# Two count buffers, later refills from an unfolded matrix and earlier row-tile requests in a fused graph network, feed-forward and attention kernel

## The chip, the cores and the metric

The kernel runs on one core of one Trainium2 chip. The core has five engines that run their own instruction streams and meet only at semaphores: TensorE (PE, matrix products into PSUM), VectorE (DVE) and ScalarE (ACT) for elementwise work, GpSimd (POOL), and SyncE (SP), which here only issues DMAs. ACT and POOL issue DMAs too, each on a queue of its own. The metric is the device time of one execution, in microseconds (us); less is better.

## The reference

A residual stream `x` of 1250 nodes by 1024 features passes four blocks: a two-layer mean-aggregating graph network, a feed-forward layer whose complex matrix is unfolded from two small tensor-train cores, a graph attention layer and a mixture of experts. The change lies in the first two, and in the projection that opens the third:

```python
def _sage_layer(h, edge_src, edge_dst, deg_inv, W_self, W_neigh, b):
    msg = h[edge_src]
    agg = jax.ops.segment_sum(msg, edge_dst, num_segments=h.shape[0])
    mean = agg * deg_inv[:, None]
    return h @ W_self + mean @ W_neigh + b

h = jax.nn.relu(_sage_layer(x, ..., W_self0, W_neigh0, b0))
out = _sage_layer(h, ..., W_self1, W_neigh1, b1)

W_real = _unfold_tt(G1_R, G2_R)
W_imag = _unfold_tt(G1_I, G2_I)
out_real = x_real @ W_real.T - x_imag @ W_imag.T + bias_real
out_imag = x_real @ W_imag.T + x_imag @ W_real.T + bias_imag

x = x + _L0_gnn_ref(_layernorm(x), src, dst, ...)
x = x + _L0_ffn_ref(_layernorm(x)[None], ...)[0]
h = _layernorm(x) @ W
```

## The kernel before

The nodes are cut into T = 10 tiles of 125 rows, the features into K = 8 slices of 128. The edges are turned into a matrix of counts (how often node s sends to node d), so that the aggregation is a dense product with it. Every fp32 operand is split into a high part (`wh`, `gh`, the first half of `xt`) and a low part (`wl`, `gl`, the second half), and a product is the sum of two or three matmuls of these parts.

The dense block has five stages on the same buffers, in this order: `self0` (class `Aggregate`), `neigh1` (`Project`), `self1` (`Aggregate`), `ffn` (`Project`, the complex projection) and `att_h` (`Project`). Each engine runs its method of each stage in turn (`dense_phase`); a stage hands over to the next in the middle of its last tile, where the methods named `..._tail`, `own_last` and `products_last` interleave the two.

**An aggregation tile.** PE forms `agg` = counts times `gh` and `gl` (L338 and L339, 2 halves x 10 source tiles x 2 = 40 matmuls), then `own` = `xt` times the stage's weights (L345 to L347, 48 matmuls). ACT scales `agg` into `mean` (L275), POOL adds the bias (in `self1` also the residual rows `x_own`, L240 and L243), DVE adds `own` and `mean` into `y` (L300). SP loads the next tile's counts into the one buffer `counts` as soon as PE has read the old one (`agg_ready`, L51), the next `xt` as soon as `own` is done (L194), `x_own` (L202), and stores `y` (L206).

**A projection tile.** SP loads a row tile into `dense_x` (L470), in `ffn` DVE normalises it (L671 statistics, POOL L511 and L513, DVE L687), PE transposes it (`turn`, L773), ACT and DVE split it into the halves of `xt` (L617, L700 or L702), PE multiplies (L782 to L784). In `neigh1` the result goes to `gh` (ACT, L625) and `gl` (DVE, L726), and `xt` goes to DRAM for `self1` (L474). In `ffn` POOL adds the bias to the row tile (L522, `biased_ready`), DVE adds the product (L714) and ACT stores it (L632).

**Weights.** A stage's eight 512 KB slices come through four buffers, `dense_raw`. ACT converts slice k to `wh` (L128), DVE subtracts for `wl` (L142), and after conversion k ACT waits for split k - 1 and reloads that buffer with the slice four further on (`refill`, L108), across stages. The slices of `ffn` come from `w_ffn` in DRAM, which POOL computes during `neigh1` (`unfold_all`, L589 to L599) in buffers that lie over `bias_row`, `x_own`, `mean` and `y`; `unfold_stored` counts its stores. During `self1`, ACT waits for all of these stores ahead of conversion 5 (K // 2 + 1):

```python
for k in range(K - 1):
    if self.before is not None and k == K // 2 + 1:
        act.wait_ge(self.before.unfold_stored, 64 * (H // 128))
    self.w.convert(act, k)
if self.before is not None:
    self.before.scalar_tail(act)
```

`scalar_tail` and DVE's `vector_tail` make `gh` and `gl` of the last `neigh1` tile, behind seven conversions or splits of `self1`. PE's first aggregation of `self1` needs that `gl` for its tenth source tile.

The order on each engine is that of the code; there is no scheduler. The end of `Aggregate.sync` before the change:

```python
loads_of(T - 1, False)
for t in range(2):
    self.after.load(sp, t, t, 0)
store(T - 2)
store(T - 1)
```

## Time and profile before

| | |
|---|---|
| median of 3 runs | 1807.09 us (1807.05 to 1808.42) |
| the profiled execution | 1803.21 us, of which its span is 1801.5 us |
| PE busy | 1584.1 us, 88% of the span |
| PE weight loads | 1294.0 us, 72% |
| DVE, POOL, ACT busy | 760.9 us (42%), 438.8 us (24%), 407.3 us (23%) |
| DMA | 226.00 MB, 125 GB/s over the span |
| mean granted TensorE clock | 0.947 of full speed |

Times within the profile are counted from the span's start. "Busy" is time with an instruction under way; consecutive matmuls overlap, so a matmul's own duration is longer than the distance to the next one. `<-` in brackets behind an idle time names what ended it: an engine and the instruction whose semaphore came last, or a DMA. SPq and ACTq are the instructions by which SP and ACT issue DMAs. The granted clock is 1.00 at 2.4 GHz and 0.50 at 1.2 GHz.

### The profile page before, as it was taken

Reading aid. Unit: us, or ns where it says so; the run is one execution under the profiler, and the core shown is the slowest. Engines: PE = TensorE matmul, PEld = TensorE weight load, DVE = VectorE, ACT = ScalarE, POOL = GpSimd, SP = SyncE. Lnnn points to the kernel's source line nnn. Section 1 sums busy time; section 2 is a strip of 40 time slices with the busy share of each in tenths; the row PEclk is TensorE's granted clock in tenths of the full one; section 3 lists DMA queues with packets and bytes.
Section 4 is the critical chain, followed back from the end, with each engine's and each line's share of the span. In section 5 each row is a group of like instructions: output and inputs, shape, how many; then the busy total and the mean of one; then the engine's idle time right before and its main releaser. Section 6 shows DMA issues by size and latency. Waiting matters only on the chain. (4 is left out here: it accounts for less than half of the span.)

```text
span 1801.5 us, 24047 instructions
## 1 busy us (share of the span) xinstructions
PE 1584.1 (88%) x7651; PEld 1294.0 (72%) x7652; DVE 760.9 (42%) x1331; ACT 407.3 (23%) x635; POOL 438.8 (24%) x487
## 2 busy tenths in 40 slices
PE   1999999699999989999889999598983399979996
PEld 0676676577777867777668878477762299979995
DVE  7766664200023231000534565478775533353311
ACT  2112211200012121000200211123333044553421
POOL 5000000011114672223322100123333133342322
PEclk9999999899999999999989999799995599999998
DMA  3233332632236444333432310112224175786433
GB/s 122 98 104 95 113 98 81 228 111 101 107 137 232 186 165 146 144 128 131 172 126 86 117 53 31 63 59 109 109 101 151 65 223 147 206 238 190 93 70 81
DMA packets 62882, 226.00 MB, mean 125 GB/s; under 512 B 17403, under 2 KB 18171, under 8 KB 60663
## 3 DMA queue, kind: packets, MB, share of 16 engines
q1 hardware_dynamic: 44832, 159.43, 25.1%
q0 software_dynamic: 9888, 35.67, 8.2%
q10 hardware_dynamic: 8116, 30.29, 5.1%
q8 instruction: 28, 0.46, 0.1%
q14 instruction: 18, 0.15, 0.0%
HBM read 148.40 MB, written 76.98 MB: 125 GB/s over the span
## 5 line engine op out<-in xcount | busy, mean ns | idle before, releaser
L782 PE MATMUL dense_own<-wh,dense_xt 128*125 128x512 f32 x480 | 192.9, 402 | 2.9 <-issue 1.8
L784 PE MATMUL dense_own<-wh,dense_xt 128*125 128x512 f32 x480 | 190.3, 396 | 0.0
L783 PE MATMUL dense_own<-wl,dense_xt 128*125 128x512 f32 x480 | 189.7, 395 | 0.0
L338 PE MATMUL dense_agg<-gh,counts 125*125 125x512 f32 x400 | 160.9, 402 | 22.5 <-DVE gl L726 12.3
L300 DVE TENSOR_TENSOR dense_y<-dense_own,dense_mean 125x512 f32<-125x512 f32 x40 | 25.8, 686 | 326.5 <-PE dense_own L347 326.1
L339 PE MATMUL dense_agg<-gl,counts 125*125 125x512 f32 x400 | 159.7, 399 | 0.0
L1332 PE MATMUL neigh_counted<-graph_hot_src,graph_hot_dst 128*125 128x416 f16 (+1 forms) x612 | 123.2, 356 | 13.9 <-DVE graph_hot_src L1274 13.9
L345 PE MATMUL dense_own<-wh,dense_xt 128*125 128x512 f32 x320 | 127.3, 398 | 4.3 <-DVE wl L142 4.3
L347 PE MATMUL dense_own<-wh,dense_xt 128*125 128x512 f32 x320 | 127.0, 397 | 0.0
L346 PE MATMUL dense_own<-wl,dense_xt 128*125 128x512 f32 x320 | 126.4, 395 | 0.0
L1332 PEld LDWEIGHTS neigh_counted<-graph_hot_src,graph_hot_dst 128*125 128x125 f16 x612 | 76.4, 139 | 59.9 <-DVE graph_hot_src L1274 41.9
L1274 DVE TENSOR_SCALAR graph_hot_src<-graph_node,graph_src 128x1250 f16<-128x1250 f16 x204 | 117.3, 575 | 0.0
L782 PEld LDWEIGHTS dense_own<-wh,dense_xt 128*125 128x125 f32 x480 | 89.5, 186 | 25.0 <-issue 2.2
L338 PEld LDWEIGHTS dense_agg<-gh,counts 125*125 125x125 f32 x400 | 75.7, 189 | 42.9 <-DVE gl L726 12.7
L784 PEld LDWEIGHTS dense_own<-wh,dense_xt 128*125 128x125 f32 x480 | 89.4, 186 | 23.1
L783 PEld LDWEIGHTS dense_own<-wl,dense_xt 128*125 128x125 f32 x480 | 89.5, 186 | 21.6
L1716 PE MATMUL att_acc<-gh,att_ph 125*125 125x512 f32 x200 | 82.8, 414 | 14.0 <-DVE att_pl L1641 14.0
L275 ACT ACTIVATE dense_mean<-dense_agg,dense_dinv 125x512 f32<-125x512 f32 x36 | 22.8, 684 | 307.2 <-PE dense_agg L339 305.1
L339 PEld LDWEIGHTS dense_agg<-gl,counts 125*125 125x125 f32 x400 | 75.4, 188 | 19.2
L1272 DVE TENSOR_SCALAR graph_hot_dst<-graph_node,graph_dst 128x125 f16 (+1 forms) x204 | 59.9, 294 | 55.4 <-PE neigh_counted L1332 40.9
L1717 PE MATMUL att_acc<-gl,att_ph 125*125 125x512 f32 x200 | 81.2, 406 | 0.0
L1718 PE MATMUL att_acc<-gh,att_pl 125*125 125x512 f32 x200 | 80.7, 404 | 0.0
(306 smaller groups left out, 3273.0 us busy)
## 6 DMA issues: line engine op xcount, KB each, us to landing
dense_xt<-xt SPq DMA_DIRECT2D x20, 1000.0 KB, 5.0
expert_up_raw<-in_gate_up_t SPq DMA_DIRECT2D x16, 1056.0 KB, 5.1
counts<-counts_by_src SPq DMA_DIRECT2D x20, 610.4 KB
xt<-neigh_xt SPq DMA_DIRECT2D x10, 1000.0 KB, 10.2
xt<-dense_xt SPq DMA_DIRECT2D x10, 1000.0 KB, 8.8
dense_x<-x SPq DMA_DIRECT2D x20, 500.0 KB
dense_raw<-in_w_self ACTq DMA_DIRECT2D x16, 512.0 KB
expert_down_raw<-in_down_t SPq DMA_DIRECT2D x16, 512.0 KB, 6.4
```

The costliest lines, as they stand in the source:

```text
L338: pe.matmul(d.agg[u][j][0:P, :], d.counts[:, k, :], d.gh[0:P, k, cols], start=k == 0, stop=False)
L339: ins = pe.matmul(d.agg[u][j][0:P, :], d.counts[:, k, :], d.gl[0:P, k, cols], start=False, stop=k == T - 1)
L345: pe.matmul(d.own[u][j][0:P, :], xt[:, 0, k, :], d.wh[:, k, cols], start=k == 0, stop=False)
L346: pe.matmul(d.own[u][j][0:P, :], xt[:, 0, k, :], d.wl[:, k, cols], start=False, stop=False)
L347: return pe.matmul(d.own[u][j][0:P, :], xt[:, 1, k, :], d.wh[:, k, cols], start=False, stop=k == K - 1)
L782: pe.matmul(d.own[u][j][0:P, :], d.xt[u][:, 0, k, :], d.wh[:, k, cols], start=k == 0, stop=False)
L783: pe.matmul(d.own[u][j][0:P, :], d.xt[u][:, 0, k, :], d.wl[:, k, cols], start=False, stop=False)
L784: return pe.matmul(d.own[u][j][0:P, :], d.xt[u][:, 1, k, :], d.wh[:, k, cols], start=False, stop=k == K - 1)
L1274: dve.tensor_scalar(hot_src[h][:, :], graph.node[:, :], graph.src[:, bass.ds(c * TILES + h, 1)], None, ALU.is_equal).then_inc(hot_ready, 1)
L1332: mm = pe.matmul(counted[0:P, j, 0:n], hot_dst[h][:, :], hot_src[h][:, at:at + n], start=False, stop=False)
L1716: pe.matmul(acc[u][j][0:P, :], ph[u][:, k, :], gh[0:P, k, cols], start=k == 0, stop=False)
L1717: pe.matmul(acc[u][j][0:P, :], ph[u][:, k, :], gl[0:P, k, cols], start=False, stop=False)
```

## The change

There are three edits, all in the dense block.

- **Two count buffers.** `counts` becomes a pair; the second lies over the first buffer of `xt` (`xt[0]`), which only projections use. Tile t uses buffer t % 2, with a semaphore for each. The counts of tile 1 are requested at the start of an aggregation, ahead of the first `xt`; from then on tile t + 1 is requested when tile t - 1 has been read.
- **Refills from the unfolded matrix.** ACT's wait for `unfold_stored` ahead of conversion 5 goes. In `self1` the four refills that read `w_ffn` are no longer issued behind the conversions; ACT waits for the unfolded matrix after all conversions, ahead of the first scaling, and issues one refill behind the scaling of each of the tiles 0 to 3.
- **Row tiles requested sooner.** SP requests row tiles 0 and 1 of the following projection behind the store of tile T - 4 (tile 6) in place of behind the loads of the last tile, and row tile 2 ahead of the last `y` store in place of behind it.

```diff
+        self.counts = [counts, Map(nc, local.at, "dense")("counts", [P, T, P], F32R)]
...
+        self.next_unfolded = index + 1 == d.UNFOLDED
...
         act.activation(d.wh[:, k, :], d.raw[:, n % d.SLOTS, :], ACT.Copy).then_inc(self.high, 1)
-        if k:
+        if k and not (self.next_unfolded and k > K - d.SLOTS):
             self.refill(act, k - 1)
...
+    def store(self, sp, t):
+        sp.wait_ge(self.y_ready, 2 * t + 2)
+        sp.dma_start(node_rows(self.out, t), d.y[:, :]).then_inc(self.y_stored, 16)
...
             if not first:
-                sp.wait_ge(self.agg_ready, 2 * t)
-                load_counts(sp, d.counts, self.counts_by_src, self.counts_loaded, t)
+                if not isinstance(t, int) or t + 1 < T:
+                    sp.wait_ge(self.agg_ready, 2 * t)
+                    load_counts(sp, d.counts[u], self.counts_by_src, self.counts_loaded[u], t + 1)
                 sp.wait_ge(self.own_ready, 2 * t)
...
+            if first:
+                load_counts(sp, d.counts[1], self.counts_by_src, self.counts_loaded[1], 1)
             sp.dma_start(d.xt[1][:, :, :, :].bitcast(F32),
...
         loads_of(0, True)
-        with sp.Fori(1, T - 1) as t:
+        loads_of(1, False)
+        store(0)
+        with sp.Fori(1, T // 2 - 1) as pair:
+            for side in range(2):
+                loads_of(pair * 2 + side, False, 1 - side)
+                store(pair * 2 + (side - 1))
+        for t in range(2):
+            self.after.load(sp, t, t, 0)
+        for t in range(T - 2, T):
             loads_of(t, False)
             store(t - 1)
-        loads_of(T - 1, False)
-        for t in range(2):
-            self.after.load(sp, t, t, 0)
-        store(T - 2)
-        store(T - 1)
...
         for k in range(K - 1):
-            if self.before is not None and k == K // 2 + 1:
-
-                act.wait_ge(self.before.unfold_stored, 64 * (H // 128))
             self.w.convert(act, k)
...
-        self.w.refill(act, K - 1)
+        if not self.w.next_unfolded:
+            self.w.refill(act, K - 1)
...
-        with act.Fori(0, T // 2 - 1) as pair:
+        if self.w.next_unfolded:
+
+            act.wait_ge(self.before.unfold_stored, 64 * (H // 128))
+        for t in range(4):
+            scale(t, t % 2)
+            if self.w.next_unfolded:
+                self.w.refill(act, K - d.SLOTS + t)
+        with act.Fori(2, T // 2 - 1) as pair:
...
-                self.before.out_stored(sp, T - 3)
+                self.before.out_stored(sp, T - 4)
...
             self.before.out_stored(sp, T - 2)
-            step(0, 0)
+            self.load(sp, 2, 0, 1)
+            self.before.store(sp, T - 1)
+            if self.xt_out is not None:
+                self.store_xt(sp, 0, 0)
             step(0, 1)
```

ACT at the start of `self1`, from conversion 4 to the first two scalings, before (L128 is the conversion, L108 the request of a slice, L625 `gh` of the last `neigh1` tile):

```order
L128 ACTIVATE wh<-dense_raw 128x1024 [waits neigh1_w_used,dense_raw_loaded0]
L108 DMA dense_raw<-in_w_self 128x1024 [waits self1_w_low]
L128 ACTIVATE wh<-dense_raw 128x1024 [waits neigh1_w_used,dense_raw_loaded1,neigh1_unfold_stored]
L108 DMA dense_raw<-w_ffn 128x1024 [waits self1_w_low]
L128 ACTIVATE wh<-dense_raw 128x1024 [waits neigh1_w_used,dense_raw_loaded2]
L108 DMA dense_raw<-w_ffn 128x1024 [waits self1_w_low]
L625 ACTIVATE gh<-dense_own 125x512 [waits neigh1_acc_ready] x2
L128 ACTIVATE wh<-dense_raw 128x1024 [waits neigh1_acc_ready,dense_raw_loaded3]
L108 DMA dense_raw<-w_ffn 128x1024 [waits self1_w_low] x2
```

And after, the same place (L133, L111 and L646 are the same three lines, L286 the scaling):

```order
L133 ACTIVATE wh<-dense_raw 128x1024 [waits neigh1_w_used,dense_raw_loaded0]
L111 DMA dense_raw<-in_w_self 128x1024 [waits self1_w_low]
L133 ACTIVATE wh<-dense_raw 128x1024 [waits neigh1_w_used,dense_raw_loaded1]
L133 ACTIVATE wh<-dense_raw 128x1024 [waits neigh1_w_used,dense_raw_loaded2]
L646 ACTIVATE gh<-dense_own 125x512 [waits neigh1_acc_ready] x2
L133 ACTIVATE wh<-dense_raw 128x1024 [waits neigh1_acc_ready,dense_raw_loaded3]
L286 ACTIVATE dense_mean_2290<-dense_agg,dense_dinv 125x512 [waits self1_agg_ready,self1_y_ready,neigh1_unfold_stored]
L286 ACTIVATE dense_mean_2291<-dense_agg,dense_dinv 125x512
L111 DMA dense_raw<-w_ffn 128x1024 [waits self1_w_low]
```

Conversions 5 and 6 and `gh` no longer stand behind `neigh1_unfold_stored`; the first scaling does, and the requests of `w_ffn` follow the scalings.

SP from the last tile of `self1` into `ffn`, before (L470 is the load of a row tile, L206 the store of `y`):

```order
L51 DMA counts<-counts_by_src 125x1250 [waits self1_agg_ready]
L194 DMA dense_xt_2297<-xt 128x2000 [waits self1_own_ready]
L202 DMA dense_x_own<-in_x 125x1024 [waits self1_mean_ready]
L470 DMA dense_x_2298<-x 125x1024 [waits self1_y_stored]
L470 DMA dense_x_2299<-x 125x1024 [waits self1_y_stored]
L206 DMA x<-dense_y 125x1024 [waits self1_y_ready] x2
L470 DMA dense_x_2298<-x 125x1024 [waits ffn_biased_ready,ffn_turned_ready,self1_y_stored]
L470 DMA dense_x_2299<-x 125x1024 [waits ffn_biased_ready,ffn_turned_ready]
```

And after, from behind the loop over the tiles 2 to 7 (L488, L187, L207 and L215 are the row tile, the store, `xt` and `x_own`):

```order
L488 DMA dense_x_2299<-x 125x1024 [waits self1_y_stored]
L488 DMA dense_x_2300<-x 125x1024 [waits self1_y_stored]
L51 DMA dense_counts<-counts_by_src 125x1250 [waits self1_agg_ready]
L207 DMA dense_xt_2298<-xt 128x2000 [waits self1_own_ready]
L215 DMA dense_x_own<-in_x 125x1024 [waits self1_mean_ready]
L187 DMA x<-dense_y 125x1024 [waits self1_y_ready]
L207 DMA dense_xt_2298<-xt 128x2000 [waits self1_own_ready]
L215 DMA dense_x_own<-in_x 125x1024 [waits self1_mean_ready]
L187 DMA x<-dense_y 125x1024 [waits self1_y_ready]
L488 DMA dense_x_2299<-x 125x1024 [waits ffn_biased_ready,ffn_turned_ready,self1_y_stored]
L187 DMA x<-dense_y 125x1024 [waits self1_y_ready]
L488 DMA dense_x_2300<-x 125x1024 [waits ffn_biased_ready,ffn_turned_ready]
```

Row tiles 0 and 1 moved ahead of the loads of the tiles 8 and 9, row tile 2 ahead of the last store.

SP at the start of `self1`, before:

```order
L194 DMA dense_xt_2297<-xt 128x2000 [waits neigh1_acc_ready,neigh1_xt_stored1,neigh1_xt_stored0]
L202 DMA dense_x_own<-in_x 125x1024 [waits neigh1_unfold_stored]
L209 UNCONDITIONAL_BRANCH
L209 ISA
L51 ISA [waits self1_agg_ready]
```

And after:

```order
L51 DMA dense_counts<-counts_by_src 125x1250 [waits neigh1_acc_ready,neigh1_xt_stored1,neigh1_xt_stored0]
L207 DMA dense_xt_2298<-xt 128x2000
L215 DMA dense_x_own<-in_x 125x1024 [waits neigh1_unfold_stored]
L51 DMA counts<-counts_by_src 125x1250 [waits self1_agg_ready]
L207 DMA dense_xt_2298<-xt 128x2000 [waits self1_own_ready]
L215 DMA dense_x_own<-in_x 125x1024 [waits self1_mean_ready]
```

A counts load (of tile 1) stands ahead of the first `xt`; the start of `self0` reads the same but for the waits.

## Rows read from the trace of the kernel before

**Rows 1.** Window, loop of `self1`: length, busy of PE PEld DVE ACT POOL, clock, DMA, GB/s

```profile
710.00:860.00 150.00, 150.00 (x645) 119.52 (x645) 9.02 (x14) 8.87 (x14) 37.28 (x24) 1.00 0.35 130
```

**Rows 2.** Timeline of PE: start, us, line, operation, count, idle time before and releaser

```profile
352.31 0.74 PE L345 MATMUL dense_own<-wh,dense_xt 128*125 128x512 f32 x1 [4.35 <-DVE wl L142]
561.50 1.07 PE L773 MATMUL dense_agg<-dense_ident,dense_x 125*128 125x125 f32 x8 [1.68 <-DMA dense_x<-h]
679.96 0.79 PE L338 MATMUL dense_agg<-gh,counts 125*125 125x512 f32 x1 [12.25 <-DVE gl L726]
879.92 1.07 PE L773 MATMUL dense_agg<-dense_ident,dense_ffn_xn 125*128 125x125 f32 x8 [2.95 <-DVE dense_ffn_xn L687]
888.39 0.47 PE L782 MATMUL dense_own<-wh,dense_xt 128*125 128x512 f32 x1 [1.81 <-issue]
899.28 1.07 PE L773 MATMUL dense_agg<-dense_ident,dense_ffn_xn 125*128 125x125 f32 x8 [2.29 <-DVE dense_ffn_xn L687]
916.75 1.93 PE L773 MATMUL dense_agg<-dense_ident,dense_ffn_xn 125*128 125x125 f32 x8 [8.07 <-DVE dense_ffn_xn L687]
```

**Rows 3.** Windows behind three of these waits, columns as in rows 1

```profile
680.00:683.20 3.20, 3.20 (x8) 2.50 (x9) 1.73 (x2) 0.61 (x1) 0.00 (x0) 0.50 0.96 256
878.00:882.00 4.00, 2.08 (x14) 1.84 (x14) 4.00 (x2) 0.00 (x0) 3.92 (x3) 1.00 0.31 129
916.70:922.20 5.50, 5.45 (x17) 4.66 (x18) 3.85 (x8) 1.07 (x2) 2.37 (x1) 0.50 0.20 60
```

**Rows 4.** Timeline of DVE, start of `self1`: splits, `gl`, the first `y`

```profile
654.98 10.34 DVE L142 TENSOR_TENSOR wl<-dense_raw,wh 128x1024 fp32r<-128x1024 f32 x5 [1.14 <-ACT wh L128]
676.94 2.36 DVE L142 TENSOR_TENSOR wl<-dense_raw,wh 128x1024 fp32r<-128x1024 f32 x2 [11.63 <-ACT wh L128]
679.22 1.28 DVE L726 TENSOR_TENSOR gl<-dense_own,gh 125x512 fp32r<-125x512 f32 x2
698.24 1.29 DVE L300 TENSOR_TENSOR dense_y<-dense_own,dense_mean 125x512 f32<-125x512 f32 x2 [16.37 <-PE dense_own L347]
```

**Rows 5.** Timeline of ACT, start of `self1`: conversions and slice requests

```profile
656.87 0.34 ACTq L108 DMA_DIRECT2D dense_raw<-in_w_self  x1
661.43 0.34 ACTq L108 DMA_DIRECT2D dense_raw<-in_w_self  x1
661.87 1.06 ACT L128 ACTIVATE wh<-dense_raw 128x1024 fp32r<-128x1024 f32 x1 [1.82 <-DVE wl L142]
663.66 0.34 ACTq L108 DMA_DIRECT2D dense_raw<-in_w_self  x1
675.86 1.06 ACT L128 ACTIVATE wh<-dense_raw 128x1024 fp32r<-128x1024 f32 x1 [12.93 <-DMA w_ffn<-unfold_minus]
```

**Rows 6.** Timeline of SP, end of `self1`: requests of row tiles

```profile
862.85 0.73 SPq L470 DMA_DIRECT2D dense_x<-x  x2
901.98 18.94 SPq L470 DMA_DIRECT2D dense_x<-x  x3
```

**Rows 7.** Timeline of DVE and POOL, start of `ffn`

```profile
874.56 1.29 DVE L671 BATCH_NORM_STATS2 dense_stats<-dense_x 125x6 f32<-125x512 f32 x2 [11.12 <-DMA dense_x<-x]
877.04 2.83 DVE L687 TENSOR_SCALAR dense_ffn_xn<-dense_x,dense_moments,dense_rstd 125x1024 f32<-125x1024 f32 x1 [0.95 <-POOL dense_rstd L513]
913.42 1.29 DVE L671 BATCH_NORM_STATS2 dense_stats<-dense_x 125x6 f32<-125x512 f32 x2 [10.70 <-DMA dense_x<-x]
889.64 2.39 POOL L522 TENSOR_TENSOR dense_ffn_biased<-dense_x,dense_ffn_bias_row 125x1024 f32<-125x1024 f32 x1 [5.85 <-DMA dense_ffn_bias_row<-in_ffn_bias]
```

**Rows 8.** First `xt` of `self1`: request, issue to landing, and a window with counts alone

```profile
663.61 0.35 SPq L194 DMA_DIRECT2D dense_xt<-xt  x1
...
dense_xt<-xt SPq DMA_DIRECT2D x1, 1000.0 KB, 8.6
...
710.00:714.00 4.00, 4.00 (x18) 3.17 (x18) 0.00 (x0) 0.00 (x0) 2.71 (x3) 1.00 0.32 133
```

**Rows 9.** Timeline of ACT, weight slices in the first tile of `self0`

```profile
349.95 1.06 ACT L128 ACTIVATE wh<-dense_raw 128x1024 fp32r<-128x1024 f32 x1 [5.72 <-DMA dense_raw<-in_w_self]
```

More of the change, by code:

```diff
@@ L178, in turned_free, with loads_of @@
         eng.wait_ge(self.mean_scaled, 2 * (T - 1))
+    def store(self, sp, t):
+        sp.wait_ge(self.y_ready, 2 * t + 2)
+        sp.dma_start(node_rows(self.out, t), self.d.y[:, :]).then_inc(self.y_stored, 16)
     def sync(self, sp):
         d = self.d
-        def loads_of(t, first):
+        def loads_of(t, first, side=None):
+            u = (t + 1) % 2 if isinstance(t, int) else side
             if not first:
-                sp.wait_ge(self.agg_ready, 2 * t)
-                load_counts(sp, d.counts, self.counts_by_src, self.counts_loaded, t)
+                if not isinstance(t, int) or t + 1 < T:
+                    sp.wait_ge(self.agg_ready, 2 * t)
+                    load_counts(sp, d.counts[u], self.counts_by_src, self.counts_loaded[u], t + 1)
                 sp.wait_ge(self.own_ready, 2 * t)
-            elif self.before is not None:
-                for u in range(2):
-                    sp.wait_ge(self.before.xt_stored[u], 16 * (T // 2))
-                sp.wait_ge(self.before.acc_ready, 2 * T)
+            else:
+                if self.before is not None:
+                    for i in range(2):
+                        sp.wait_ge(self.before.xt_stored[i], 16 * (T // 2))
+                    sp.wait_ge(self.before.acc_ready, 2 * T)
+            if first:
+                load_counts(sp, d.counts[1], self.counts_by_src, self.counts_loaded[1], 1)
             sp.dma_start(d.xt[1][:, :, :, :].bitcast(F32),
@@ L2412, in gnn_ffn_gnn_moe_kernel @@
     scores = place("scores", [P, T, 2], F32, HANDED_AT)
-    counts_loaded = [nc.alloc_semaphore(f"counts_loaded{i}") for i in range(2)]
+    counts_loaded = [[nc.alloc_semaphore(f"counts_loaded{i}{u}") for u in range(2)] for i in range(2)]
     def clear_semaphores(before):
```

21 lines of the change are left out of this document (10 added, 11 removed).

## The prediction

> **What bounds the kernel now.** I read the table of engine times first: TensorE (PE) is busy 88% of the span, the next engine 42%. So the question is where PE stands still, and whether the edit reaches those places. The windows view answers for the steady loop of `self1`: 150.00 us busy in 150.00, 645 matmuls, 0.2326 us each [rows 1]. PE never waits for a counts tile there, so a second count buffer has nothing to give in the loop; a tile is 40 + 48 matmuls, 20.5 us. The timeline of PE then shows where it does wait. [rows 2] has every wait over 1.2 us from the block's first matmul to its last stage: 4.35 us in the first tile of `self0`, 1.68 in `neigh1`, 12.25 in the first tile of `self1`, and 2.95, 1.81, 2.29 and 8.07 within 40 us at the start of `ffn`. All lie where one stage hands over to the next, none in a loop. Behind the two longest the granted clock is at its lower level: 0.50 at 680.0 and at 916.7; behind the 2.95 us it stays 1.00 [rows 3].
>
> What ends each wait. **`self1`**: PE waits for `gl` of the last tile, which VectorE (DVE) makes behind seven weight splits. The first five end at 665.32, the sixth starts at 676.94 [rows 4]; its `wh` stood on ScalarE (ACT), which waited 12.93 us for the last store of the unfolded matrix [rows 5]. **`ffn`**: row tile 0 is requested at 862.85 and used at 874.56, 11.7 us later; row tile 2 is requested at 901.98, behind the store of the last `y`, and used at 913.42, 11.4 us later [rows 6, 7]. **`neigh1`**: PE waits for the load of row tile 2, which stands behind the same store.
>
> **The change part by part.** The sum is made on the profiled execution, 1803.21 us; the median of the runs is 3.88 higher, and the difference is carried over to 1807.09.
>
> *Unfold wait and refills, start of `self1`.* ACT no longer waits before conversion 5. It is free at 663.66 + 0.34 = 664.0. Slice 6 is asked for at 661.43; slice 4 took at most 5.0 us (656.87 to 661.87) [rows 5], so conversion 6 starts near 666.4. DVE, done with split 4 at 665.32, runs splits 5 and 6. How long? The five that ran while GpSimd (POOL) was unfolding took 10.34/5 = 2.07 us, the two after it 1.18 [rows 4]. Now these two run beside the unfolding as well, so I take 2.07: end 669.5, then `gl` at 1.28/2, PE on at 670.2 instead of 679.96: **-9.8** (by 1.18 it would be -11.5; if slice 6 needs 8 us, -7.5). The Trainium skill, GPSIMD Engine Reference, Key points, says that POOL shares its SBUF interfaces with DVE and collides with DVE instructions that read two SBUF inputs. The split is one of these and its two durations agree with the rule; by it the gain is the smaller one, without it 1.7 us more. The wait left is about 2.5 us, a length behind which the clock stayed up [rows 2, 3], so the eight matmuls at the low level get back 3.20 - 8 x 0.2326 = **-1.3**. The four refills go out one per tile, 0.33 us of ACT's queue each beside PE's work, for slices of the next stage: nothing. ACT's new place for the unfold wait ends at 675.9, PE's first sums at 670.2 + 22 x 0.2326 = 675.3, and the scaling behind it has a tile of time: nothing.
>
> *Counts of tile 1 ahead of the first `xt`.* In `self1` SP now sends 610.4 KB before the 1000 KB that PE needs for its own product. A counts load alone moves 133 GB/s at a DMA share of 0.32, so it takes 625,050/133,000 = 4.7 us on a third of the engines [rows 8]. `xt` landed 8.6 us after 663.61, at 672.2 [rows 8]; behind counts I put it at 676.9, against PE's 675.3: **+1.6**, between 0 (two thirds of the engines do not carry counts) and 4.7. In `self0` the same request goes ahead of `xt` while the weight slices load. PE's 4.35 us there are a wait for slice 6, for which ACT waits 5.72 us [rows 9]. The next counts load follows when it did before, so one more is in flight: 0 (slack hides it) to +4.7 (all of it); I take the middle, **+2.5**, since this row shows a stretch that DMA holds up already. The Trainium skill, DMA: Bandwidth & Descriptors, "Issuing engines are not separate DMA queues", states that transfers of all issuers run on the same 16 engines and interleave. By it SP's request does slow ACT's slices; if the queues were separate, this term would be 0. No row here separates the two.
>
> *Row tile 2, both projections.* SP asks for it before the last `y` store. In `neigh1` the request moves to when tile 0 is turned, 5.6 us before the first product: the **-1.7** goes, PE's own work is next. In `ffn` it also waits for POOL's first bias sum, now at 889.64 for 2.39 us [rows 7]; that comes earlier too, see below.
>
> *Row tiles 0 and 1 of both.* They are asked for over a tile sooner. In `ffn` the statistics then follow the `y` sum of tile 8 directly. The normalising step waits only for the last aggregate, which PE ends 24 matmuls before 879.92 - 2.95 = 877.0, so at 871.4, and by its 2.83 us [rows 7] it is done at 874.3. PE turns tile 0 at 877.0: **-2.95**. DVE's splits start 5.5 us sooner, ACT's refills too, so the **-1.8** of the first product (it waits for tile 0's lower half) goes as well. The second turn waits for a normalisation behind split 5, that is behind a slice's landing; this chain moves 5.5 to 6 us and PE 4.8, so about 1.4 of 2.29 stays: **-0.9**. POOL's last tile no longer stands behind late statistics; its bias sum ends 5 us sooner, at 887, so row tile 2 goes out at 887, by the 11.4 us of now it is there at 898.4, and by the 3.3 us from there to the turn now (913.42 to 916.75) it is ready at 901.7. PE wants it at 916.75 - 8.07 - 5.7 = 903.0: **-8.07**, with 1.3 us to spare. The low clock behind it goes: 5.45 us for 8 transposes (1.07) and 9 matmuls (2.09) leaves **-2.3**. Cover that thins: SP now stands at the store of tile 6, and two 500 KB loads go ahead of the counts of tile 9 and the `xt` of tile 8. PE has 40 x 0.2326 = 9.3 us of sums behind each `xt` request, so I cost this at 0, and at +2.4 per aggregation if `xt` took the 11.7 us of row tile 0.
>
> *Everything else* (two semaphores, unrolled SP and ACT loops, no counts load for a tile past the end) has PE work over it: 0.
>
> **Sum.** -9.8 - 1.3 + 1.6 + 2.5 - 1.7 - 2.95 - 1.8 - 0.9 - 8.07 - 2.3 = **-24.7**: 1803.2 to 1778.5 in a profile, 1807.1 to **1782.4** in the median. The best of each term (-11.5, -1.3, 0, 0, -1.7, -17.4 with all of `ffn`) is -32, 1775; the worst (-7.5, 0, +4.7, +4.7, 0, -10 with a second turn still late, +4.8 for `xt`) is -3, 1804; these do not all come together.
>
> **Rivals.** (a) *Only the `ffn` part holds.* A new wait, for `xt` or slice 6, takes the old one's place in `self1`, long enough that the clock falls: that place gives 4 in place of 9.5. Against it: slice 4 came in 5 us. 1807.1 - 19.2 = 1788. (b) *Only the `self1` part holds.* In `ffn` the weight slices and POOL, not the row tiles, set the pace: half of the 8.07 and the low clock stay. For it: POOL waits 5.85 us for its bias row before the sum that frees the request [rows 7]. 1807.1 - 18.4 = 1789. (c) *No change that counts:* all at their worst, 1804. POOL would have to hold `self1`: its mean of tile 0 comes late, and the `y` sum at 698.24 [rows 4] stays where it is. Against it: PE needs that `y` only at tile 2, at 670.2 + 5.1 + 11.2 + 9.3 + 11.2 = 707, so 9 us stand between. (d) *Slower: `xt` stands behind smaller transfers on SP's queue* at four places, the first tile and tile 8 of both aggregations. The price is one for one beyond the slack; it decides from 24.7/4 = 6.2 us each on top of my sum. The nearest row, 11.7 us for a load behind two others [rows 6, 7], gives 2.4 at tile 8 and 4.7 at a start, so it would have to be worse than anything seen; at 7 us each, 1810.
>
> **How the numbers follow.** Forecast 0.66 (its own range 1775 to 1787), (a) 0.13, (b) 0.13, (c) 0.04, (d) 0.04. The likeliest gives 1782.4; the range 1774 to 1793 takes in the forecast, (a), (b) and part of the bounds. A measurement of this kernel can tell about 0.2%, 3.6 us. Faster by more: forecast, (a) and (b), 0.92; within: 0.04; slower: 0.04.
>
> **What would show it.** In the profile after: PE's wait in the first tile of `self1` near 2.5 us in place of 12.25, ACT's conversion 5 without a wait, the clock at 1.00 behind it; the 8.07 and 2.95 absent from PE's waits in `ffn`, and no low clock there; the wait in the first tile of `self0` at 6 to 7 us in place of 4.35; the loops still without idle time. Wrong would be a wait of PE for `xt` over 3 us at any place, a longer tile in the loops, or a wait of over 2 us at the third turn in `ffn`.

## The result and the profile after

| | before | after |
|---|---|---|
| median of 4 runs each | 1807.07 us (1803.33 to 1808.42) | 1785.40 us (1785.17 to 1785.49) |
| ratio of the medians | | 0.9883 (95%: 0.9866 to 0.9900) |
| the profiled execution, its span | 1803.21, 1801.5 us | 1785.33, 1783.7 us |
| mean granted clock | 0.947 | 0.950 |

The change saves 21.7 us in the medians and 17.9 us between the two profiled executions. A second measurement on another chip, beside its own runs of the kernel before, gave 1786.65 against 1804.94 us, a ratio of 0.9902 (0.9881 to 0.9923), 18.3 us. The forecast was 24.7 us.

The timeline of PE after shows every wait over 1.2 us from the block's first matmul to the last stage. Columns are start, length in us, line, operation, and in brackets the idle time before it and what ended it. (L363 is the first of the three `own` products, L356 the first `agg` product, L794 the turn, L803 the projection's first product.)

```profile
345.71 0.79 PE L363 MATMUL dense_own<-wh,dense_xt 128*125 128x512 f32 x1 [6.70 <-DMA dense_xt<-xt]
356.88 0.50 PE L363 MATMUL dense_own<-wh,dense_xt 128*125 128x512 f32 x1 [1.29 <-DVE wl L147]
673.33 0.79 PE L356 MATMUL dense_agg<-gh,counts 125*125 125x512 f32 x1 [2.92 <-DVE gl L747]
848.07 0.49 PE L363 MATMUL dense_own<-wh,dense_xt 128*125 128x512 f32 x1 [2.83 <-DMA dense_xt<-xt]
891.03 1.07 PE L794 MATMUL dense_agg<-dense_ident,dense_ffn_xn 125*128 125x125 f32 x8 [1.85 <-DVE dense_ffn_xn L708]
1029.07 0.50 PE L803 MATMUL dense_own<-wh,dense_xt 128*125 128x512 f32 x1 [1.90 <-DVE dense_xt L723]
```

Beside [rows 2]: the 12.25 of `self1` is 2.92, the 1.68 of `neigh1` and the 2.95, 1.81 and 8.07 of `ffn` are gone, the second turn keeps 1.85 of 2.29. The 4.35 in the first tile of `self0` has become 6.70 + 1.29, and two waits are new: 2.83 for the `xt` of tile 8 of `self1`, and 1.90 at the start of `att_h`, where before has 1.11.

The same windows as in [rows 1, 3] (length, then busy time of PE, PEld, DVE, ACT, POOL, granted clock, DMA share, GB/s): the loop of `self1`, two stretches behind its first wait, and the stretch of the third turn in `ffn`.

```profile
710.00:860.00 150.00, 147.17 (x632) 116.95 (x631) 9.40 (x15) 8.88 (x14) 35.10 (x22) 1.00 0.38 139
673.30:676.50 3.20, 3.17 (x8) 2.48 (x9) 1.62 (x2) 1.06 (x1) 2.65 (x5) 0.50 0.39 151
676.50:680.00 3.50, 3.50 (x11) 2.76 (x10) 0.17 (x1) 0.00 (x0) 0.80 (x2) 0.61 0.82 310
897.60:903.10 5.50, 5.50 (x30) 4.52 (x29) 2.56 (x5) 1.07 (x2) 2.39 (x1) 1.00 0.31 118
```

The loop is full but for the 2.83 us of tile 8. Behind the 2.92 us in `self1` the clock is at its lower level, 13 matmuls long where it was 7 before. The third turn of `ffn` runs at the upper level, where [rows 3] has 0.50.

**The ledger.** For each stage I set the start of the same instruction of PE in the two traces side by side; a negative number is a gain. Block start -0.3; first tile of `self0` **+4.9**; start of `neigh1` **-1.9**; start of `self1` **-8.3**; tile 8 of `self1` **+3.1**; start of `ffn` **-16.5**; start of `att_h` **+0.8**; sum -18.3, of which -17.9 is left at the end. Between these places the shift stays within 0.15 us.

### The profile page after: what moved, and what is told of

The parts are those of the page before. It is cut to its first block and busy times, and to the rows that moved or that the text cites. A ratio compares the mean times of both kernels' runs of the same rounds, so it can differ in the third digit from the quotient of the medians.

```text
span 1783.7 us, 23970 instructions
## 1 busy us (share of the span) xinstructions
PE 1583.8 (89%) x7651; PEld 1293.6 (73%) x7652; DVE 763.6 (43%) x1331; ACT 407.3 (23%) x635; POOL 443.8 (25%) x487
## 5 line engine op out<-in xcount | busy, mean ns | idle before, releaser
L803 PE MATMUL dense_own<-wh,dense_xt 128*125 128x512 f32 x480 | 192.1, 400 | 1.9 <-DVE dense_xt L723 1.9
L363 PE MATMUL dense_own<-wh,dense_xt 128*125 128x512 f32 x320 | 128.3, 401 | 10.8 <-DMA dense_xt<-xt 9.5
L803 PEld LDWEIGHTS dense_own<-wh,dense_xt 128*125 128x125 f32 x480 | 89.0, 185 | 23.7 <-DVE dense_xt L723 2.3
L805 PEld LDWEIGHTS dense_own<-wh,dense_xt 128*125 128x125 f32 x480 | 89.0, 185 | 23.0
L356 PE MATMUL dense_agg<-gh,counts 125*125 125x512 f32 x200 | 82.1, 410 | 13.2 <-DVE dense_ident L323 10.3
L286 ACT ACTIVATE dense_mean<-dense_agg,dense_dinv 125x512 f32<-125x512 f32 x36 | 22.8, 685 | 305.6 <-PE dense_agg L357 297.1
L357 PE MATMUL dense_agg<-gl,counts 125*125 125x512 f32 x200 | 81.1, 406 | 0.0
L147 DVE TENSOR_TENSOR wl<-dense_raw,wh 128x1024 fp32r<-128x1024 f32 x40 | 59.2, 1504 | 50.6 <-ACT wh L133 50.3
L363 PEld LDWEIGHTS dense_own<-wh,dense_xt 128*125 128x125 f32 x320 | 60.0, 187 | 27.1 <-DMA dense_xt<-xt 10.4
```

The source lines that it names most:

```text
L356: pe.matmul(d.agg[u][j][0:P, :], d.counts[u][:, k, :], d.gh[0:P, k, cols], start=k == 0, stop=False)
L357: ins = pe.matmul(d.agg[u][j][0:P, :], d.counts[u][:, k, :], d.gl[0:P, k, cols], start=False, stop=k == T - 1)
L363: pe.matmul(d.own[u][j][0:P, :], xt[:, 0, k, :], d.wh[:, k, cols], start=k == 0, stop=False)
L803: pe.matmul(d.own[u][j][0:P, :], d.xt[u][:, 0, k, :], d.wh[:, k, cols], start=k == 0, stop=False)
L805: return pe.matmul(d.own[u][j][0:P, :], d.xt[u][:, 1, k, :], d.wh[:, k, cols], start=False, stop=k == K - 1)
```

## The experiments

Ratios are to the kernel before, run beside each kernel on the same chip, with 95% intervals. "Shift" is the start of the same PE instruction less that in the profile of before. L numbers in rows are those of the kernel named.

**Each edit alone.** First the two count buffers alone, made from the changed kernel (row tile 2 goes back behind the last `y` store too; cuts are marked by dots):

```diff
-        for t in range(2):
-            self.after.load(sp, t, t, 0)
-        for t in range(T - 2, T):
-            loads_of(t, False)
-            store(t - 1)
+        loads_of(T - 2, False)
+        store(T - 3)
+        loads_of(T - 1, False)
+        for t in range(2):
+            self.after.load(sp, t, t, 0)
+        store(T - 2)
+        store(T - 1)
...
-    UNFOLDED = 3
+    UNFOLDED = 99
...
+            if self.before is not None and k == K // 2 + 1:
+                act.wait_ge(self.before.unfold_stored, 64 * (H // 128))
             self.w.convert(act, k)
```

> The kernel before with the first edit alone: two count buffers, the counts of tile 1 ahead of the first xt. Theory (the losses at the start of self0 belong to this edit): PE's first product of self0 waits about 6.7 us for xt and the stage runs 4.7 us late from tile 1 on, as in the changed kernel; in self1 the old wait of about 12 us stays and hides the request; nothing in the loops. Sum +4 to +5 us against before. Rival (the second buffer pays something back in the loops, or the late start is not of this edit): within 1 us of before, first-tile wait of self0 near 4.4 us.

Measured: 1810.89 us, ratio 1.0041 (1.0027 to 1.0055): 7 us slower than before. The first tile of `self0` waits 6.52 us for `xt` and shifts by 5.4 us; nothing is gained in a loop. That is a little over the theory's 4 to 5 us; its profile (1814.16 us) loses 2.6 us more at the row tile in `neigh1`, where its requests are those of before (a wait of 2.71 us for 1.68, and a low clock), and 3.0 at the start of `self1` (15.55 for 12.25; see the kernel without the refills). Alone, the second buffer only costs.

Then the refills alone, on the kernel before with its one buffer:

```diff
-        if k:
+        if k and not (self.next_unfolded and k > K - d.SLOTS):
             self.refill(act, k - 1)
...
-            if self.before is not None and k == K // 2 + 1:
-                act.wait_ge(self.before.unfold_stored, 64 * (H // 128))
...
+        for t in range(4):
+            scale(t, t % 2)
+            if self.w.next_unfolded:
+                self.w.refill(act, K - d.SLOTS + t)
```

> The kernel before with the second edit alone: no unfold wait ahead of conversion 5 of self1, refills from the unfolded matrix one per tile. Theory: PE's wait at the start of self1 falls from 12.25 to 2.5 to 3.5 us, the clock still falls to 0.50 behind it for some 5 us, net 8 to 10 us less; nothing else moves. Rival (the xt of self1 or its slices become the gate once the wait is gone): the first product of self1 waits 2 us or more, net 4 to 6 us.

Measured: 1802.73 us (12 runs, 1791.77 to 1808.18), ratio 0.9985 (0.9965 to 1.0005): no difference that counts. In its profiled execution (1795.31 us) PE's wait at the start of `self1` is short:

```profile
674.68 0.50 PE L345 MATMUL dense_agg<-gh,counts 125*125 125x512 f32 x1 [1.91 <-DVE gl L733]
```

The shift goes from +5.1 to -5.3 there, 10.4 us, but not all of that is the edit's. In this execution the unfolded matrix is whole 2.7 us sooner than before (POOL goes on behind it at 673.44; before at 676.12), and PE comes 5.1 us later. With the old wait PE would have started about 2.7 us sooner than 679.96, at 677.3, so my estimate of the edit's worth in this profile is 2.6 us. Before it, 4.6 us are lost in `neigh1`, at the row tile that edit 3 brings forward (a wait of 3.92 us and a low clock behind it; the same wait is 1.68 and 2.71 us in the two other kernels with the old order). Why the median of its twelve runs shows 1 us and its profile 8 stays open; no other kernel here spreads so widely.

The row tiles alone:

```diff
+        with sp.Fori(1, T - 2) as t:
+            loads_of(t, False)
+            store(t - 1)
+        for t in range(2):
+            self.after.load(sp, t, t, 0)
+        for t in range(T - 2, T):
+            loads_of(t, False)
+            store(t - 1)
...
-            step(0, 0)
+            self.load(sp, 2, 0, 1)
+            self.before.store(sp, T - 1)
+            if self.xt_out is not None:
+                self.store_xt(sp, 0, 0)
```

> The kernel before with the third edit alone: row tiles 0 and 1 of the next projection behind the store of tile 6, row tile 2 ahead of the last store. Theory: ffn gains about 16.5 us, neigh1 about 1.9, and one wait of about 3 us for the xt of tile 8 of self1 is new; net -15 to -16 us. Rival (that wait comes of the two count buffers, because counts are then in flight with the row tiles): no wait at tile 8, net -18 to -19 us.

Measured: 1806.78 us, ratio 1.0016 (1.0002 to 1.0030), where my theory had a gain. PE's waits in its two aggregations, behind the row tiles:

```profile
507.83 0.79 PE L340 MATMUL dense_agg<-gh,counts 125*125 125x512 f32 x1 [4.76 <-DMA counts<-counts_by_src]
...
858.66 0.79 PE L340 MATMUL dense_agg<-gh,counts 125*125 125x512 f32 x1 [9.67 <-DMA counts<-counts_by_src]
```

`ffn` gains its 16.5 us, and `self0` and `self1` give back 7.4 and 12.7 (waits and low clock). With one buffer a counts load is requested when PE has read the old one, and two 500 KB row tiles ahead of it are more than the 48 `own` matmuls cover. So the second buffer is not idle capital: it is what edit 3 stands on.

**Edits 1 and 3 without the refills** show the same from the other side. The edit is the second and third part of the first diff (`UNFOLDED = 99` and the wait ahead of conversion 5), on the changed kernel.

> The changed kernel without the second edit: two count buffers and the early row tiles, the unfold wait ahead of conversion 5 as in the kernel before. Theory (the second buffer is what lets the row tiles be requested early): no wait for counts at tile 8 of either aggregation, where the third edit alone had 4.8 and 9.7 us; a wait of about 3 us for the xt of tile 8 of self1; ffn gains its 16 us; the 12 to 15 us wait at the start of self1 is back; 8 to 12 us less than before. Rival (the waits for counts were of the third edit's order on SP's queue alone): they stay, and the kernel is within 3 us of before.

Measured: 1795.57 us, ratio 0.9946 (0.9930 to 0.9962). The two edits, which alone cost 7 and 3 us, gain 9.4 together: PE waits for no counts in this kernel. DVE's splits and PE's wait at the start of `self1`:

```profile
659.18 8.33 DVE L147 TENSOR_TENSOR wl<-dense_raw,wh 128x1024 fp32r<-128x1024 f32 x4 [0.15 <-ACT wh L133]
683.86 2.36 DVE L147 TENSOR_TENSOR wl<-dense_raw,wh 128x1024 fp32r<-128x1024 f32 x2 [16.34 <-ACT wh L133]
...
686.87 0.79 PE L358 MATMUL dense_agg<-gh,counts 125*125 125x512 f32 x1 [16.34 <-DVE gl L749]
```

The wait is 4.1 us longer than the 12.25 of [rows 2]. The early row tile in `neigh1` does hold up the last `y` store there (556.22 instead of 548.00, of which 4.7 are the shift of `self0`), and the unfolding starts behind it. But most of that is made up again: the last stores of the matrix go out 2.2 us later than before (673.24 against 671.03), and PE itself is 2.8 us later. What is longer is their landing. POOL's idle time behind these stores, here, with the count buffers alone and with the row tiles alone:

```profile
683.03 0.54 POOL L235 DMA_DIRECT2D dense_bias_row<-in_bias  x1 [7.46 <-DMA w_ffn<-unfold_minus]
...
687.59 0.54 POOL L237 DMA_DIRECT2D dense_bias_row<-in_bias  x1 [10.15 <-DMA w_ffn<-unfold_minus]
...
683.83 0.54 POOL L224 DMA_DIRECT2D dense_bias_row<-in_bias  x1 [2.75 <-DMA w_ffn<-unfold_minus]
```

Before has 2.75 as well. So of the four kernels with the old wait, the two that send the counts of tile 1 ahead of the first `xt` of `self1` have late stores and waits of 16.34 and 15.55 us; the row tiles alone have 11.75. This is read from the rows; no run changes that request alone with the old wait in place, and behind edit 2 the same idle time is 3.26 to 8.01 us with the early counts and without. Edit 2 hides it: in the changed kernel the unfolded matrix comes 6 us later than before (682.04 against 675.86) and PE doesn't notice. Edit 2 is worth 9 us beside the others (1795.57 against 1786.65), against 1 alone.

**One buffer, edits 2 and 3**, with row tiles 0 and 1 behind the loads of tile 8, so that they stand in front of fewer loads:

```diff
+        loads_of(T - 2, False)
+        for t in range(2):
+            self.after.load(sp, t, t, 0)
+        store(T - 3)
+        loads_of(T - 1, False)
+        store(T - 2)
```

> One count buffer as in the kernel before, with the second and third edits, and row tiles 0 and 1 requested behind the loads of tile 8. Theory (the second count buffer serves only to carry the row tiles requested ahead of tile 8's loads; placed behind them they need none): no wait for counts or xt at tile 8 of either aggregation, the first tile of self0 as in the kernel before, the ffn gain whole; 7 to 8 us less than the changed kernel, 1777 to 1778.5. Rival (with one buffer the counts of tile 9 still stand behind the row tiles or the row tiles come too late): a wait of 3 to 10 us at tile 9 or at the first turn of ffn, 1783 or more.

Measured: 1793.67 us, ratio 0.9937 (0.9917 to 0.9957), 12 us under before; the rival holds, not the theory. The same kernel with two buffers (below) has 1780.20 beside it, so the buffer is worth 13.5 us here. `self0` is free of its cost (shift +0.5), but PE waits for counts twice in `self1`:

```profile
695.54 0.79 PE L348 MATMUL dense_agg<-gh,counts 125*125 125x512 f32 x1 [5.31 <-DMA counts<-counts_by_src]
868.71 0.79 PE L348 MATMUL dense_agg<-gh,counts 125*125 125x512 f32 x1 [6.55 <-DMA counts<-counts_by_src]
```

The first of these comes with edit 2. PE ends the sums of tile 0 at about 679, and the counts leave within 1 us of that, but PE has them only 15.6 us later. The loads that wait for the unfolded matrix go out at the same moment:

```profile
679.31 0.30 SPq L208 DMA_DIRECT2D dense_x_own<-in_x  x1
679.33 0.34 ACTq L109 DMA_DIRECT2D dense_raw<-w_ffn  x1
679.58 0.54 POOL L227 DMA_DIRECT2D dense_bias_row<-in_bias  x1 [4.61 <-DMA w_ffn<-unfold_minus]
679.95 0.29 SPq L51 DMA_DIRECT2D counts<-counts_by_src  x1
```

Before, `x_own` left at 675.85 and these counts at 687.12, and PE did not wait. That the counts land late because of the three loads ahead of them is read from these rows; no run moves those loads alone.

**The order of the first requests.** Counts of tile 1 behind the first `xt` in place of ahead of it:

```diff
-            if first:
-                load_counts(sp, d.counts[1], self.counts_by_src, self.counts_loaded[1], 1)
             sp.dma_start(d.xt[1][:, :, :, :].bitcast(F32),
                          self.xt_in[bass.ds(t, 1), :, :, :, :].rearrange("o p a k n -> (o p) a k n")).then_inc(self.xt_loaded, 16)
+            if first:
+                load_counts(sp, d.counts[1], self.counts_by_src, self.counts_loaded[1], 1)
```

> The changed kernel with the counts of tile 1 requested behind the first xt instead of ahead of it. Theory A (the order on SP's queue is what costs): the 6.7 us wait for xt in the first tile of self0 goes and 4 to 5 us come back, about 1781. Theory B (the weight slices pace the first tile, and they are slowed by the extra 610 KB in flight, whatever its place): PE waits for the slices instead, splits 3 to 7 end within 1.5 us of where they end in the changed kernel, and 0 to 2 us come back, 1783.5 to 1785.5.

Measured: 1784.76 us, ratio 0.9892 (0.9871 to 0.9914), the same as the changed kernel, as theory B has it. The wait for `xt` in `self0` is gone, and six for weight splits stand in its place; three of them:

```profile
342.24 0.50 PE L363 MATMUL dense_own<-wh,dense_xt 128*125 128x512 f32 x1 [1.85 <-DVE wl L147]
345.86 0.50 PE L363 MATMUL dense_own<-wh,dense_xt 128*125 128x512 f32 x1 [1.97 <-DVE wl L147]
...
352.52 0.49 PE L363 MATMUL dense_own<-wh,dense_xt 128*125 128x512 f32 x1 [1.93 <-DVE wl L147]
```

`self0` ends 0.3 us sooner than in the changed kernel. What costs there is the volume of one more load in a stretch that DMA sets, not the place in SP's queue. SP's counts slow ACT's slices: ACT waits 5.41 us ahead of its second conversion here and 5.44 in the changed kernel, 2.25 before. This tells shared from separate queues, and it agrees with the Trainium skill, DMA: Bandwidth & Descriptors, "Issuing engines are not separate DMA queues".

**Counts of tile 1 as late as before, with two buffers:**

```diff
-            if first:
-                load_counts(sp, d.counts[1], self.counts_by_src, self.counts_loaded[1], 1)
...
+                if isinstance(t, int) and t == 1:
+                    sp.wait_ge(self.agg_ready, 2 * t)
+                    load_counts(sp, d.counts[1], self.counts_by_src, self.counts_loaded[1], 1)
...
         loads_of(1, False)
+        load_counts(sp, d.counts[0], self.counts_by_src, self.counts_loaded[0], 2)
         store(0)
```

> The changed kernel, two count buffers kept, but the counts of tile 1 requested where the kernel before did it (once tile 0 has been aggregated) and those of tile 2 behind the loads of tile 1. Theory (the volume of DMA in flight beside the weight slices sets the first tile of self0, not the order on the queue): the first tile of self0 ends where it does in the kernel before, 4 to 5 us sooner than in the changed kernel, about 1781. Rival (four slices and one xt are slow by themselves): 0 to 1 us.

Measured: 1790.90 us, ratio 0.9916 (0.9895 to 0.9938). From the block's first matmul to the loop of `self0` this profile loses 2.6 us, the changed kernel's 4.9. One pair does not price the early request, though. The six profiles whose first requests are those of before lose 0.0 (before, which is the measure, and one buffer), 1.0 (refills alone), 1.1 (the four moves), 2.5 (row tiles alone) and 2.6 us there; the seven with the early counts lose 4.6 to 5.4. So the early request costs about 4 us, the difference of the means 5.1 and 1.2, and some 2 us are scatter between executions. The theory holds within that scatter. In `self1` the place of before is too late, as with one buffer; SP and then PE:

```profile
680.24 0.30 SPq L216 DMA_DIRECT2D dense_x_own<-in_x  x1
680.59 0.34 SPq L51 DMA_DIRECT2D dense_counts<-counts_by_src  x1
...
696.74 0.79 PE L358 MATMUL dense_agg<-gh,dense_counts 125*125 125x512 f32 x1 [6.78 <-DMA dense_counts<-counts_by_src]
```

The early request thus costs about 4 us in `self0` and saves 6.8 and a low clock in `self1`, where it goes out ahead of the unfold wait and of the loads that this wait lets go.

**Row tiles 0 and 1 behind the loads of tile 8**, all else as changed (the lines of the one-buffer diff above):

> The changed kernel with row tiles 0 and 1 of the next projection requested behind the loads of tile 8 instead of ahead of them, still a tile sooner than before the change. Theory (the xt of tile 8 lands late because two 500 KB loads stand ahead of it on SP's queue): PE's 2.83 us wait at tile 8 of self1 goes, ffn keeps its gain, 2.5 to 3 us less than the changed kernel, about 1782.5. Rival (the wait at tile 8 comes of the counts of tile 9, requested at the same time): it stays near 2.8 us, 1785.

Measured: 1780.20 us, ratio 0.9857 (0.9835 to 0.9879), 5 to 6 us under the medians of the changed kernel. PE has no wait at tile 8, which is the 3 us of the theory; where the other 2 to 3 come from, its profile (1783.28 us, the slowest of its four runs) doesn't show. The DMA view of the `xt` of tile 8 in the changed kernel (KB, us from issue to landing):

```profile
dense_xt<-xt SPq DMA_DIRECT2D x1, 1000.0 KB, 12.1
```

The same here:

```profile
dense_xt<-xt SPq DMA_DIRECT2D x1, 1000.0 KB, 4.9
```

What happened to it in the changed kernel is in the timeline of SP

```profile
829.05 0.66 SPq L488 DMA_DIRECT2D dense_x<-x  x2
829.75 0.34 SPq L51 DMA_DIRECT2D dense_counts<-counts_by_src  x1
835.93 0.35 SPq L207 DMA_DIRECT2D dense_xt<-xt  x1
```

and in three windows of the same stretch (columns as above; DMA share is the last but one):

```profile
829.00:836.00 7.00, 7.00 (x32) 5.58 (x31) 0.00 (x0) 0.00 (x0) 1.31 (x2) 1.00 0.27 99
836.80:841.00 4.20, 4.20 (x20) 3.35 (x19) 0.52 (x1) 0.00 (x0) 0.00 (x0) 1.00 0.94 252
841.50:848.00 6.50, 3.75 (x16) 2.61 (x15) 0.00 (x0) 1.27 (x2) 0.00 (x0) 1.00 0.32 125
```

The two row tiles and the counts, 1.65 MB, run on about a third of the engines at 125 to 133 GB/s, so they last some 12 us. `xt` starts at once on all engines (share 0.94), and most of it is through by 841; then the share is back at a third until it lands at 848. The part of `xt` that goes through the busy third waits for what stands there. I read the last step from the shares; no view shows a single engine's queue.

**`gl` of the last `neigh1` tile behind five splits** in place of seven (DVE; ACT's `gh` likewise):

```diff
         for k in range(K - 1):
+            if self.before is not None and k == K // 2 + 1:
+                self.before.vector_tail(dve)
             self.w.split(dve, k)
-        if self.before is not None:
-            self.before.vector_tail(dve)
```

> The changed kernel with gh and gl of the last neigh1 tile made behind five conversions and splits of self1 instead of seven. Theory: PE's 2.92 us wait at the start of self1 goes and with it the low clock behind it, but the first xt, requested behind the counts of tile 1, lands later than the 675.4 us at which PE would then want it, and PE waits 0 to 3 us there; 3 to 5.5 us less than the changed kernel, 1780 to 1782.5. Rival (the late splits now hold PE): waits for splits 5 to 7 in the first product of self1, 0 to 2 us less.

Measured: 1785.76 us, ratio 0.9895 (0.9873 to 0.9917), no gain over the changed kernel, where the theory had 3 to 5.5 us. The wait for `gl` is gone, and this one comes 8 us later in PE's timeline:

```profile
680.93 0.79 PE L363 MATMUL dense_own<-wh,dense_xt 128*125 128x512 f32 x1 [4.24 <-DMA dense_xt<-xt]
```

The window behind it has the low clock (the last but two of its columns):

```profile
680.90:684.00 3.10, 3.07 (x7) 2.46 (x8) 0.00 (x0) 0.93 (x2) 0.54 (x1) 0.50 0.18 67
```

The first `xt` of `self1`, behind the counts of tile 1, is the next limit at this place. The 2.92 us for `gl` had covered it.

**The four moves together**: in `self0` the counts of tile 1 as late as before, in `self1` behind the first `xt`, row tiles 0 and 1 behind the loads of tile 8, and `gl` behind five splits. The diff is that of the four experiments above; only the first two are now told apart by stage:

```diff
+            if first and self.before is not None:
+                load_counts(sp, d.counts[1], self.counts_by_src, self.counts_loaded[1], 1)
...
+                if isinstance(t, int) and t == 1 and self.before is None:
+                    sp.wait_ge(self.agg_ready, 2 * t)
+                    load_counts(sp, d.counts[1], self.counts_by_src, self.counts_loaded[1], 1)
```

> The changed kernel with four moves: in self0 the counts of tile 1 are requested once tile 0 has been aggregated, as before the change; in self1 they are requested behind the first xt, ahead of SP's unfold wait; row tiles 0 and 1 behind the loads of tile 8; gh and gl of the last neigh1 tile behind five conversions and splits. Theory (the ledger of waits holds and each of the four has its own cause): no wait for xt over 1.5 us in the first tile of either aggregation, none at tile 8, no wait for gl at the start of self1; against the changed kernel 2 to 4 us in self0, 4 to 6 in self1, 3 at tile 8, together 8 to 12 us, 1773 to 1777. Rival (the transfers only move their collision to another place): a new wait of 3 us or more at tile 1 or 2 of self1 or at the first turn of ffn, 1780 to 1784.

Measured: **1777.41 us** (5 runs, 1774.85 to 1782.59), ratio 0.9847 (0.9825 to 0.9869), 8 to 9 us under the changed kernel and the fastest here. Shifts by stage: `self0` +1.1, `neigh1` -1.9, `self1` -6.9, tile 8 0, `ffn` -18.1, `att_h` 0. What is left in `self1` is the next request in line; SP and then PE:

```profile
676.51 0.28 SPq L218 DMA_DIRECT2D dense_x_own<-in_x  x1
676.83 0.34 SPq L51 DMA_DIRECT2D counts<-counts_by_src  x1
682.69 0.35 SPq L208 DMA_DIRECT2D dense_xt<-xt  x1
...
696.11 0.79 PE L369 MATMUL dense_own<-wh,dense_xt 128*125 128x512 f32 x1 [4.16 <-DMA dense_xt<-xt]
```

The first tile has no wait left (the shift there is -14), then tile 1 gives 7 us back, by a wait for its `xt` and 14 matmuls at the low level: that `xt` is asked for behind `x_own` and the counts of tile 2, which stood at the unfold wait, and lands 13.4 us later. So the rival's condition, a new wait of 3 us or more at tile 1, came true beside the theory's gains, and the time is at the upper end of the theory's range.

**The changed kernel again**, beside the four moves and the kernel without the refills:

> The changed kernel once more, beside the two below on the same chip. Theory: 1785 to 1786, within 2 us from run to run, the ratio to before 0.986 to 0.990; where a run differs, it is by whether the clock fell behind one of the waits of about 3 us (2.6 to 2.9 us each).

Measured: 1786.65 us (6 runs, 1783.15 to 1793.59), ratio 0.9902 (0.9881 to 0.9923); the expected 2 us from run to run are 10. In its profile PE waits where it did, 7.06 us for `xt` in `self0` and 2.98 at tile 8. At the start of `self1` the clock falls only 1.6 us behind the wait and for 7 matmuls in place of 13, and an `xt` wait shows up at tile 1:

```profile
674.58 0.50 PE L356 MATMUL dense_agg<-gh,counts 125*125 125x512 f32 x1 [3.04 <-DVE gl L747]
704.99 0.50 PE L363 MATMUL dense_own<-wh,dense_xt 128*125 128x512 f32 x1 [2.31 <-DMA dense_xt<-xt]
```

So `self1` gains 6.1 us here where the first profile has 8.3: the same program, with a shorter low clock and a new wait.

## Why the prediction was right, and where its terms were off

The time was in the range and near the forecast, and by the forecast's own mechanism: both main parts hold, so rivals (a) and (b) fall. The time alone (1785.40 and 1786.65 for a forecast of 1782.4) would not tell it from their 1788 and 1789; the ledger by stage does. Term by term, in the ledger of the profiles:

- **`self1`, forecast -9.5, measured -8.3.** ACT's conversion 5 has no wait for the unfolded matrix, which ends the first scaling instead; DVE runs seven splits in 14.99/7 = 2.14 us each:

```profile
666.38 1.06 ACT L133 ACTIVATE wh<-dense_raw 128x1024 fp32r<-128x1024 f32 x1 [1.18 <-DVE wl L147]
668.16 1.06 ACT L133 ACTIVATE wh<-dense_raw 128x1024 fp32r<-128x1024 f32 x1 [0.71 <-DMA dense_raw<-in_w_self]
682.04 0.69 ACT L286 ACTIVATE dense_mean<-dense_agg,dense_dinv 125x512 f32<-125x512 f32 x1 [6.63 <-DMA w_ffn<-unfold_minus]
...
657.67 14.99 DVE L147 TENSOR_TENSOR wl<-dense_raw,wh 128x1024 fp32r<-128x1024 f32 x7 [1.14 <-ACT wh L133]
672.59 1.27 DVE L747 TENSOR_TENSOR gl<-dense_own,gh 125x512 fp32r<-125x512 f32 x2
```

  The choice of 2.07 us per split, the value beside POOL's unfolding, was right; without edit 2 the same two splits take 2.36/2 = 1.18 us behind it. The wait left was forecast at about 2.5 us and is 2.92. Two sub-terms failed and nearly cancel, which is luck. *The clock:* I said that it would stay up behind such a wait, from the one 2.95 us row of [rows 2, 3]; it fell, for longer than before (13 matmuls at 0.427 in place of 0.233 us against 7), which makes +1.2 of a forecast -1.3. *`xt`:* forecast +1.6, measured 0 here; the slow stretch of sums gave it the time. Take the wait for `gl` away and it is 4.24 us.
- **`self0`, forecast +2.5, measured +4.9,** just past its upper bound of 4.7. The mechanism was the one named, one more load in a stretch that DMA sets; to count half of it was the wrong choice, since all seven profiles with the request lose 4.6 to 5.4 us. ACT's conversions there show the slices late, 5.44 us at the second where before has 2.25 (first line):

```profile
336.72 1.06 ACT L128 ACTIVATE wh<-dense_raw 128x1024 fp32r<-128x1024 f32 x1 [2.25 <-DMA dense_raw<-in_w_self]
...
340.55 1.06 ACT L133 ACTIVATE wh<-dense_raw 128x1024 fp32r<-128x1024 f32 x1 [5.44 <-DMA dense_raw<-in_w_self]
343.85 1.06 ACT L133 ACTIVATE wh<-dense_raw 128x1024 fp32r<-128x1024 f32 x1 [2.25 <-DMA dense_raw<-in_w_self]
347.69 1.06 ACT L133 ACTIVATE wh<-dense_raw 128x1024 fp32r<-128x1024 f32 x1 [2.78 <-DMA dense_raw<-in_w_self]
```

  The wait grew by 6.70 + 1.29 - 4.35 = 3.6 us, and the low clock behind it from 7 matmuls to 13 adds 1.2: the clock was left out of this term. By my own test, a wait for `xt` over 3 us, this counts as wrong: I had put the delay on a slice, and `xt` came later still.
- **Tile 8 of `self1`, forecast 0, measured +3.1.** The step that failed is "40 x 0.2326 = 9.3 us of sums behind each `xt` request, so I cost this at 0". The bound beside it, 11.7 - 9.3 = 2.4, was the answer: `xt` took 12.1 us. I had the row for two loads in front of a third and put it into the bound only. In `self0` the same requests make no wait.
- **`neigh1`, forecast -1.7, measured -1.9,** and **`ffn`, forecast -16.0, measured -16.5.** Each link came as worked out: row tile 2 asked for at 886.40 (forecast 887), its statistics start at 894.68, the third turn without a wait and at the full clock, 1.85 left at the second turn (forecast 1.4):

```profile
886.40 0.26 SPq L488 DMA_DIRECT2D dense_x<-x  x1
...
894.68 1.29 DVE L692 BATCH_NORM_STATS2 dense_stats<-dense_x 125x6 f32<-125x512 f32 x2 [0.20 <-DMA dense_x<-x]
```

- **`att_h`, not forecast, +0.8.** PE waits 1.90 us in place of 1.11 for DVE's half of `xt`. Over the thirteen profiles this wait is 0.31 to 1.90 us, and 1.62 in the other one of the same program, so scatter can make most of the +0.8; what sets it stays open.
- **"A second count buffer has nothing to give in the loop"** was right as far as it went, and missed what it carries. The three edits alone make +7.1, -1.1 and +3.0 us; together they make -18 to -22. I had costed the buffer at its own place only. It gives the row tiles room in SP's queue (waits of 4.76 and 9.67 us without it) and lets the counts of tile 1 go out ahead of the unfold wait (5.31 and 6.78 without that). Rival (d) had the right mechanism, transfers behind others on SP's queue, at two of its four places, for 3 and 5 us where it needed over 6.2 each.

Sum of the differences: +2.4 for `self0`, +3.1 for tile 8, +1.2 for `self1`, +0.8 for `att_h`, -0.7 for `neigh1` and `ffn`, -0.3 for the start of the block: 6.5 of the 6.4 us between -24.7 and the ledger's -18.3. The medians shown first say 21.7, the second set 18.3; the two intervals overlap, and the ledger fits the second better.

## What to carry to other kernels

Cost a buffer or an early request not only where it is used but by what it lets other requests in the same queue do: edits that cost 7 and 3 us alone gained 9 together. Read a small cost from several profiles with the request and without it: one pair said 2 us in `self0` where thirteen profiles say 4. When a request is put ahead of another, time the later one by a row in which a transfer stood behind the same volume, and put that into the sum, not only into the bound. And where a wait is shortened by moving one producer, look for the next arrival at the same place: in `self1` it was `gl`, then the first `xt`, then that of tile 1, each seen once the one before was gone.

## What the runs showed of the hardware that I had not expected

**The clock behind waits of about 3 us is not given by their length.** Over all the traces here there are twelve waits of PE of 2.62 to 2.98 us in the dense block. Behind eight the granted clock fell within 2 us of the next matmul, behind four it did not: 2.81 and 2.87 at tile 8 fell, 2.83 and 2.98 at the same tile did not. It also fell behind 1.81 and 1.91 in the kernel with the refills alone, and stayed up behind five waits of 1.93 to 2.31 in others. The low stretch is mostly 6 to 9 or 12 to 16 matmuls long, which at 0.427 in place of 0.233 us costs 1.2 to 1.7 or 2.3 to 3.1 us. This may be part of why one program's runs spread over 10 us and more (before: 1797 to 1811); that is argued, not shown.

**Loads of 125 rows keep the DMA engines busy for a third of their time at most.** Row tiles and counts ran at a share of 0.27 to 0.32 and 99 to 133 GB/s with nothing else under way, while with `xt` and its 128 rows the share was 0.94. I read this as a third of the engines; a load that uses all of them then lands only when its part behind the busy third is through: 12.1 us, against 4.9 where no row tiles are in front.
